# The last image of the first layer: attention with the values stationary, its statistics taken directly

## What was changed

For tiles 56 to 63 VectorE divides the exponentials by their row sum before the turn. These tiles are attended in four groups of two: the values are the stationary operand and the 256 columns of attention weights move, so that z comes out turned, channels on the partitions. The own image has no gram and no transposes of z; its u is made group by group (256 positions), copied to `u` in SBUF by ScalarE, and its mean and variance are taken by `bn_stats`. The statistics of the seven other images still come from the gram; both are joined by the formula for the mean and variance of two sets. The residual is added with u read from SBUF, after the joined statistics.

```diff
-VALUES_AT = {0: 4, 1: 5} | {n: n + A_LAG for n in range(BY_PE, TILES)}
+VALUES_AT = {0: 4, 1: 5} | {n: n + A_LAG for n in range(BY_PE, NT * OWN)}
...
+OTHERS = NT * OWN
+GROUPS = NT // 2
+GROUP_COLS = 2 * P
+OWN_AT = {j: OTHERS + A_LAG + 2 * j for j in range(GROUPS)}
+Z_TURNED_AT = {j: OWN_AT[j] + 1 for j in range(GROUPS - 1)}
+OWN_U_AT = {0: TILES, 1: TILES + 2, 2: TILES + 4}
+GRAM_BY_W_AT = TILES + 2
...
+        def parts_of(layer, n):
+            if layer == 1 or n < OTHERS:
+                return pt_hi[slot_of(layer, n)], pt_lo[slot_of(layer, n)]
+            group, i = divmod(n - OTHERS, 2)
+            return pair_hi[group % 2][:, i, :, :], pair_lo[group % 2][:, i, :, :]
...
+        pair_hi, pair_lo = (
+            (by_three[:, :, :].rearrange("p i (a c) -> p i a c", c=P), by_two)
+            for by_three, by_two in ((in_hi, pt_hi_own), (in_lo, pt_lo_own)))
+        def z_own_bank(j, c):
+            first = 0 if j == GROUPS - 1 else c * GROUP_COLS
+            return a_ps[:, c if j == GROUPS - 1 else j % 2, first:first + GROUP_COLS]
+        def own_u_bank(j, o):
+            first = 0 if j == GROUPS - 1 else o * GROUP_COLS
+            bank = s_ps[1][:, o, :] if j == GROUPS - 1 else m_ps[:, j % 2, :]
+            return bank[:, first:first + GROUP_COLS]
...
+            def attend_own(j):
+                last_tile = OTHERS + 2 * j + 1
+                hi, lo = pair_hi[j % 2], pair_lo[j % 2]
+                own_v = v[:, OWN % 2, :, :]
+                pe.wait_ge(pt_lo_pool[0], turned_by_dve(0, last_tile))
+                if j < 2:
+                    pe.wait_ge(z_added, OTHERS - 1 + j)
                 else:
...
+                    pe.wait_ge(z_own_lo, j if j == GROUPS - 1 else j - 1)
+                for c in range(KC):
+                    for m in range(NT):
+                        if j == 0 and c == 0 and m % 2 == 0:
+                            pe.wait_ge(v_lo_done, NT // 2 * OWN + m // 2 + 1)
+                        last = mm3(z_own_bank(j, c), own_v[:, m, rows(c)],
+                                   own_v[:, m, C + c * P:C + (c + 1) * P], hi[:, :, m, :],
+                                   lo[:, :, m, :], m == 0, m == NT - 1)
+                    if j == GROUPS - 1 or c == KC - 1:
+                        last.then_inc(own_attended, 1)
+            def own_u_part(j, o, k):
+                return mm3(own_u_bank(j, o), w0_hi[:, k, rows(o)], w0_lo[:, k, rows(o)],
...
+            def own_values(j):
+                if j == 0:
+                    pe.wait_ge(gram_added, OWN)
+                elif j == 2:
+                    pe.wait_ge(own_u_taken, 1)
+                elif j == GROUPS - 1:
+                    pe.wait_ge(others_step, 1)
+                if j == GROUPS - 1:
+                    for k in range(KC):
+                        pe.wait_ge(z_own_lo, j + 1 + k)
+                        for o in range(KC):
+                            last = own_u_part(j, o, k)
+                            if k == KC - 1:
+                                last.then_inc(own_u, 1)
+                    return
+                pe.wait_ge(z_own_lo, j + 1)
                 for o in range(KC):
                     for k in range(KC):
...
+                        last = own_u_part(j, o, k)
+                last.then_inc(own_u, 1)
...
             def gram_by_weights():
...
+                pe.wait_ge(gram_summed, 1)
+                for j in range(KC):
+                    for k in range(KC):
                         first = GRAM_SUM[k][j]
...
+                        last = mm(s_ps[0][:, j, 0:C], gram[:, first:first + P], w0_whole[:, k, :],
                                   k == 0, k == KC - 1)
...
+                    last.then_inc(gram_times_w, 1)
                 pe.wait_ge(z_mean_done, 1)
...
                 for o in range(KC):
                     for k in range(KC):
...
+                        last = mm(s_ps[1][:, 0, KC + o:KC + o + 1], w0_whole[:, k, rows(o)],
                                   z_mean[:, k:k + 1], k == 0, k == KC - 1)
                 last.then_inc(means, 1)
             def batch_moments():
...
+                pe.wait_ge(gram_weighed, KC)
+                for o in range(KC):
+                    for j in range(KC):
+                        last = mm(s_ps[1][:, 1, o:o + 1], gram_w[:, j, rows(o)], gram_mean[:, :],
...
-                for j in at_step(GRAM_OWN, g):
-                    gram_tile(OWN, j)
-                for i in at_step(TURN_Z, g):
-                    turn_z(i)
-            sum_z()
-            gram_by_weights()
-            batch_moments()
-            own_values(0)
-            own_values(1)
+                for j in at_step(OWN_U_AT, g):
+                    own_values(j)
+                for j in at_step(OWN_AT, g):
+                    attend_own(j)
+                if g == GRAM_BY_W_AT:
+                    sum_z()
+                    gram_by_weights()
+                if g == OWN_U_AT[2]:
+                    batch_moments()
+            own_values(GROUPS - 1)
             fold(1)
             fold_t_bias()
...
             def take_hi(layer, n):
-                if n >= SLOTS[layer]:
+                if layer == 0 and n >= OTHERS + 2 * 2:
+                    act.wait_ge(own_attended, (n - OTHERS) // 2 - 1)
+                elif layer == 0 and n >= OTHERS + 2:
+                    act.wait_ge(values[0], n - 3)
+                elif n >= SLOTS[layer] and not (layer == 0 and n == OTHERS + 1):
...
+            def take_z_own(j):
+                if j < GROUPS - 1:
+                    act.wait_ge(own_attended, j + 1)
+                    copy(z_own[:, 0, :, group_cols(j)],
+                         a_ps[:, j % 2, :].rearrange("p (k n) -> p k n", k=KC)).then_inc(z_own_hi, 1)
+                    return
+                for c in range(KC):
+                    act.wait_ge(own_attended, j + 1 + c)
+                    copy(z_own[:, 0, c, group_cols(j)], z_own_bank(j, c)).then_inc(z_own_hi, 1)
+            def take_own_u(j):
+                if j < GROUPS - 1:
+                    act.wait_ge(own_u, j + 1)
+                    copy(u[:, :, group_cols(j)],
+                         m_ps[:, j % 2, :].rearrange("p (k n) -> p k n", k=KC)).then_inc(own_u_taken, 1)
+                    return
+                act.wait_ge(own_stats, KC * GROUPS)
+                copy(u[:, :, group_cols(j)], s_ps[1][:, :, 0:GROUP_COLS]).then_inc(own_u_taken, 1)
...
+            def scale_own(n):
+                invert_sum(0, n)
+                dve.wait_ge(inv_sums[0], n + 1)
+                nc.vector.tensor_scalar(pexp[:, n % 2, :], pexp[:, n % 2, :],
+                                        inv_sum[:, n % NT:n % NT + 1], None, ALU.mult)\
+                    .then_inc(p_scaled, 1)
+                dve.wait_ge(p_scaled, n - OTHERS + 1)
             def turn_blocks(layer, n):
                 dve.wait_ge(exps[layer], n + 1)
+                if layer == 0 and n >= OTHERS:
+                    scale_own(n)
...
+            def weigh_gram():
+                for j in range(KC):
+                    dve.wait_ge(gram_times_w, j + 1)
+                    nc.vector.tensor_tensor(gram_w[:, j, :], s_ps[0][:, j, 0:C], w0_whole[:, j, :],
+                                            ALU.mult).then_inc(gram_weighed, 1)
+            def take_z_own_lo(j):
+                if j < GROUPS - 1:
+                    dve.wait_ge(z_own_hi, j + 1)
+                    less_hi(z_own[:, 1, :, group_cols(j)],
+                            a_ps[:, j % 2, :].rearrange("p (k n) -> p k n", k=KC),
+                            z_own[:, 0, :, group_cols(j)]).then_inc(z_own_lo, 1)
+                    return
+                for c in range(KC):
+                    dve.wait_ge(z_own_hi, j + 1 + c)
+                    less_hi(z_own[:, 1, c, group_cols(j)], z_own_bank(j, c),
+                            z_own[:, 0, c, group_cols(j)]).then_inc(z_own_lo, 1)
+            def add_own_stats(j):
+                if j < GROUPS - 1:
+                    dve.wait_ge(own_u_taken, j + 1)
+                for o in range(KC):
+                    if j == GROUPS - 1:
+                        dve.wait_ge(own_u, j + 1 + o)
+                    nc.vector.bn_stats(own_parts[:, o, j, :],
+                                       own_u_bank(j, o) if j == GROUPS - 1 else u[:, o, group_cols(j)])\
+                        .then_inc(own_stats, 1)
...
+            def take_others():
+                dve.wait_ge(means, 1)
+                nc.vector.tensor_copy(bn_mean[:, :], s_ps[1][:, 0, KC:2 * KC]).then_inc(bn_step, 1)
+                dve.wait_ge(bn_step, 1)
+                nc.vector.tensor_scalar(others_mean[:, :], bn_mean[:, :], B / OWN, None, ALU.mult)\
+                    .then_inc(bn_step, 1)
+                dve.wait_ge(bn_step, 2)
+                nc.vector.tensor_tensor(others_sq[:, :], bn_mean[:, :], others_mean[:, :], ALU.mult)\
+                    .then_inc(bn_step, 1)
+                dve.wait_ge(bn_step, 3)
```

(135 more changed lines are left out.)

26 lines of the change are left out of this document (4 added, 22 removed).

## The program it belongs to

```python
# layer 0, x: (8, 256, 32, 32), n = 1024 positions
relation = softmax(einsum('bni,bim->bnm', q, k) / dist, axis=-1)
y = einsum('bnm,bmo->bno', relation, v)           # values
u = einsum('oc,bchw->bohw', Wu, y)
mean, var = u.mean((0, 2, 3)), u.var((0, 2, 3))   # over all eight images
x1 = relu((u - mean) * rsqrt(var + eps) * gamma + beta + x)
# layer 1, one image at a time
h = group_norm(x1) * w + b
q, k, v = split(qkv_w @ h + qkv_b)
out = x1 + proj_w @ (v @ softmax(q.T @ k * scale).T) + proj_b
```

## Where the time went without the edit

| what | us |
|---|---|
| three runs | 403.90, 404.69, 444.31 (median 404.69) |
| the profiled execution's own time | 404.89 |
| its span on the slowest core | 403.1 |
| spans of the eight cores | 400.0 to 403.1 |
| PE busy in the span | 390.3 (97%) |
| DVE busy | 311.6 (77%) |
| ACT busy | 243.8 (60%) |
| POOL busy | 242.1 (60%) |

### Its profile

One profiled execution on the slowest core, in us unless ns is written; L12 is line 12 of the kernel. 1 busy time (PEld: TensorE's weight loads), 2 busy tenths in 40 slices (PEclk: granted clock), 3 DMA queues, 4 the chain that ended last, 5 costly groups with the idle time before them and its releaser, 6 DMA issues.

```text
span 403.1 us, 7114 instructions; the slowest of 8 cores (400.0 to 403.1 us)
## 1 busy us (share of the span) xinstructions
PE 390.3 (97%) x2564; PEld 348.8 (87%) x2564; DVE 311.6 (77%) x607; ACT 243.8 (60%) x392; POOL 242.1 (60%) x141
## 2 busy tenths in 40 slices
PE   8788999999999999999999999999998999999996
PEld 7467889989997998899899979999988987888996
DVE  1579999798887988797888869788855468687853
ACT  2584785777577676757775766677554225335651
POOL 0363899897788869678968878599546010012430
PEclk9899999999999999999999999999999999999999
DMA  7838759748856975796498656746654000034542
GB/s 187 296 91 212 217 135 288 213 108 243 234 136 133 264 203 132 171 231 189 106 251 235 141 123 151 203 110 147 151 164 106 0 2 2 1 70 94 125 114 69
DMA packets 48978, 60.96 MB, mean 151 GB/s; under 512 B 5424, under 2 KB 43824, under 8 KB 48560
## 3 DMA queue, kind: packets, MB, share of 16 engines
q1 hardware_dynamic: 48368, 59.99, 58.4%
q10 hardware_dynamic: 576, 0.52, 0.4%
HBM read 19.60 MB, written 1.05 MB: 51 GB/s over the span
## 4 chain that ended last, share of the span: by engine, by line
PE 68%; DVE 14%; DMA 7%; ACT 4%; issue 4%; SPq 3%; POOL 0%; DVEq 0%; ACTq 0%
PE a_ps L410 37%; PE s_ps L410 15%; PE m_ps L410 14%; DMA pt<-turned 4%; DVE turned L1010 4%; DVE pexp L983 3%; DMA tok<-x_tok_dram 3%; SPq L310 2%; DVE neg_max L1264 1%; ACT pexp L813 1%; PE s_ps L563 1%; DVE z_sum L1043 1%; ACT pt_hi L762 1%; ACT pexp L891 1%; DVE kt L949 1%
## 5 line engine op out<-in xcount | busy, mean ns | idle before, releaser
L1329 POOL TENSOR_TENSOR pt_lo<-pt,pt_hi 128x1024 fp32r<-128x1024 f32 (+2 forms) x48 | 110.0, 2292 | 79.0 <-ACT pt_hi L762 78.9
L410 PE MATMUL a_ps<-v,pt_hi 128*128 128x256 f32 x752 | 137.4, 283 | 2.1 <-DVE z_sum L1043 1.2
L410 PEld LDWEIGHTS a_ps<-v,pt_hi 128*128 128x128 f32 x752 | 119.0, 191 | 6.3 <-issue 1.9
L410 PE MATMUL a_ps<-v,pt_lo 128*128 128x256 f32 x376 | 106.1, 282 | 0.0
L813 ACT ACTIVATE pexp<-pexp,neg_max 128x1024 f32<-128x1024 f32 x64 | 73.6, 1150 | 52.0 <-DVE neg_max L988 50.7
L1010 DVE STREAM_TRANSPOSE turned<-pexp 128x1024 f32<-128x1024 f32 x69 | 96.4, 1397 | 4.1 <-ACT pexp L891 3.8
L983 DVE CUSTOM_DVE_ANT_0 pexp<-s_ps,fixed 128x1024 f32<-128x1024 f32 x63 | 76.5, 1215 | 10.1 <-PE s_ps L410 10.0
L410 PE MATMUL s_ps<-kt,qs 128*128 128x512 f32 x256 | 76.9, 422 | 3.7 <-DVE pt_lo L949 1.3
L410 PEld LDWEIGHTS a_ps<-v,pt_lo 128*128 128x128 f32 x376 | 71.7, 191 | 0.0
L762 ACT ACTIVATE pt_hi<-pt 128x1024 fp32r<-128x1024 f32 (+4 forms) x55 | 51.3, 944 | 28.9 <-DMA pt<-turned 28.7
L1329 POOL TENSOR_TENSOR in_lo<-pt,in_hi 128x1024 fp32r<-128x1024 f32 x21 | 50.5, 2406 | 26.4 <-ACT in_hi L762 26.4
(11 more groups left out here) (145 smaller groups left out, 488.9 us busy)
## 6 DMA issues: line engine op xcount, KB each, us to landing
pt<-turned SPq DMA_DIRECT2D x272, 128.0 KB, 2.7
tok<-x_tok_dram SPq DMA_DIRECT2D x16, 512.0 KB, 6.4
x_raw<-x_dram SPq DMA_DIRECT2D x14, 512.0 KB, 5.3
kt<-kt SPq DMA_DIRECT2D x6, 512.0 KB, 5.6
x_raw<-x_dram SPq DMA_DIRECT2D x4, 256.0 KB, 6.1
tok<-qkv_w_dram SPq DMA_DIRECT2D x1, 768.0 KB, 8.2
out_dram<-u SPq DMA_DIRECT2D x3, 256.0 KB, 2.2
fixed<-consts_dram SPq DMA_DIRECT2D x1, 576.0 KB, 12.4
```

Of the source, the lines that this page charges most:

```text
L410: return nc.tensor.matmul(o, a, b, start=start, stop=stop)
L1329: nc.gpsimd.tensor_tensor(by_quadrants(pt_lo, layer, n, part), by_chunks(layer, n, part), by_quadrants(pt_hi, layer, n, part).bitcast(F32) ...
```

## Timing with the edit

The kernel now needs 3.0% more time.

The changed kernel takes 416.63 us (median of four runs, 415.98 to 417.47) against 404.69 us before (403.90 to 405.11): ratio 1.0296, 95% interval 1.0269 to 1.0324, slower by 12 us. Executions in which the cores of one die showed a lower granted clock throughout, such as the 444.31 us of the kernel before, are left out of every time and ratio here. The profiled execution spans 415.6 us on its slowest core, 410.3 to 415.6 us over the eight.

What follows compares the result with a forecast made beforehand. TensorE was taken to set the pace in the own image's stretch. It saves about 6.8 us, 6.0 us is given back, net -0.8 us; division and vanished waits roughly cancel with a small gain: 403.6 us, range 400.5 to 408.0.

Steps and rivals of the forecast that it cites:

- TensorE loses 6.8 us of work: Own image's stretch: without eight gram tiles (3.3 us) and eight groups of four transposes (3.5 us), TensorE ends about 6.8 us earlier.
- Some 6.0 us are given back behind the last matmul: Behind the last matmul of u: 2.7 us to the scale plus 5.6 us residuals and statistics, 8.3 us against 2.3 before.
- The division costs 1.1 us a tile, of which buffering hides a part, and this and the waits that vanish roughly cancel: VectorE, own image's steps: 0.46 us fits idle time, 0.6 us a step delays weights up to 2.5 us; small gain left.
- TensorE's longer idle time may lower its clock: Before layer 1: TensorE, idle some 7 us, starts at a lower clock; with late weights about 413 us, slower-by-over-2% chance 0.04.
- weights that come late: Own image's early groups: weights reach TensorE late; named with the lower clock as strongest way to be slower, about 413 us.

## Looking back

### Why the prediction was wrong

The prediction was 403.6 us, no change that counts; the kernel took 416.6 us, 12 us more than before.

**The main cause.** The change takes about 6.8 us of matmuls from TensorE and pays with three things that come to more. First, the own image's statistics and residual now stand in a row behind the last matmul: from its end to the group averages 9.8 us instead of 3.1 (medians of the eight cores). Second, TensorE is idle 7.3 us of these, its granted clock falls from 2.4 to 1.2 GHz, and the first projection of layer 1 starts another 2.95 us later, with 0.75 us lost behind it. Third, the division of the exponentials makes VectorE late, so TensorE waits 4.1 to 6.9 us for weights and buffers in the own image's steps; the stretch up to the last u is 59.05 us against 59.2, as long as before, though there is less to do. Each was tested in a kernel of its own: with the own image left out of the batch statistics and the first half's residual moved ahead of the last u the changed kernel took 410.7 us, with TensorE's idle time filled by matmuls on constant data 413.7, without the division 411.2.

Point by point:

- *TensorE loses 6.8 us of work.* Borne out: without the division the stretch up to the last u was 54.9 us, 4.3 less than before, with 2.6 us of waits still in it where before there were none, so some 6.9 us less at work (4.3 + 2.6).
- *Some 6.0 us are given back behind the last matmul.* The mechanism was right, the size 0.7 us short: 6.7 us. From the last matmul to the scale it took 2.65 us, 2.7 were forecast; from the scale to the last statistics 6.4 us, 5.6 were forecast. The residual's instructions kept their price (741 against 750 ns). But the scale was ready at 336.4 us and the relu began only at 337.94: GpSimd's two small instructions for the shift took 0.70 and 0.58 us beside VectorE's residual, whose two inputs now lie in SBUF, where they had taken 0.19 us each.
- *The division costs 1.1 us a tile, of which buffering hides a part, and this and the waits that vanish roughly cancel.* This step failed. It left out a wait between two engines. Alone a division takes 0.75 us, less than forecast; one that starts within a GpSimd instruction ends about 0.55 us behind it, and the eight take 1.66 us in the mean and 2.88 at worst. The six steps from the scaling of tile 57 to that of tile 63 grew from 25.1 to 30.1 us. Put alone into the kernel before, the division made it slower by 8.7 us (412.84). A VectorE instruction of nearly the same bare length without the wait cost 2.6 us in the changed kernel, the division 5.4. Nor was there a gain to cancel it: before, TensorE had no wait over 0.1 us in this stretch on seven of the eight cores. And even without the division 2.6 us of waits stood there that the sum had at nothing, most of them for a transfer queued behind the load of layer 1's weights. The Trainium skill, in "SBUF — State Buffer", section "Who interferes with whom", has a pair of ports shared by VectorE and GpSimd, held by whichever starts first to the end of its instruction; `tensor_scalar` is among the operations that can take it. The division's six waits agree; the `bn_stats` rows of 0.69 us show no such wait. By the same section an instruction of VectorE with two inputs in SBUF contends with GpSimd's reads; the 0.70 and 0.58 us above agree.
- *TensorE's longer idle time may lower its clock.* This was named as the way to be slower, with about 413 us and a small chance, and stood outside the sum. It happened on all eight cores; with the idle time filled the kernel was 2.95 us faster. So the sum lacked 3 us that the prediction itself had thought of. The other part of that sentence, weights that come late, happened as well.

With those terms the medians add up: -0.15 in the first stretch, +6.7, +2.95, +0.75 is 10.3 us. Slowest core against slowest core the spans differ by 12.5 us: 10.6 in the last three stretches, 0.6 in the first, and 1.4 ahead of it, since the scaling of tile 57 starts at 272.9 us instead of 271.5. No division has run by then. Over the eight cores that start lies between 269.6 and 271.5 us before and between 269.8 and 273.3 after, and what moves it is open. On three of the eight cores TensorE's clock also fell for some microseconds between 300 and 307 us, but not on the slowest.

### What to carry to other kernels

Before work moves from behind running matmuls, where it is hidden, to the place after the last one, add up its row of dependent instructions, and add what TensorE's clock loses if nothing runs meanwhile: here 6.7 us and 3.7 us against 6.8 us of matmuls saved. An instruction put on VectorE next to a busy GpSimd should be priced with GpSimd's instruction lengths, not its own. And where only 0.46 us of a 3.88 us step is idle on an engine, more work than that is already a delay: 0.69 us added, without any wait for GpSimd, made the steps 4.16 us. Compare the work added with the slack first.

### What the runs showed of the hardware

- A `tensor_scalar` of 128x1024 fp32 within SBUF takes 0.75 us on VectorE alone and up to 2.88 us beside GpSimd, and the profile counts the wait as busy. GpSimd waits in its turn: its 128x512 subtraction took 1.75 us behind a division, 1.29 us otherwise.
- GpSimd's multiplication and subtraction of 128x2 for the shift took 0.70 and 0.58 us beside a VectorE instruction with two inputs in SBUF, 0.19 us each otherwise.
- `bn_stats` of 512 columns in SBUF takes 0.69 us whether GpSimd runs or not.
- With the own image left out of the statistics TensorE's clock fell to 1.2 GHz within 0.8 us of the end of the second of two waits, 1.51 and 1.88 us long, with 4.1 us between them that held the last u, a fold and one-column matmuls. In the kernel before it stayed at 2.4 GHz with one wait of 0.58 us there, and with the idle time filled it stayed there with waits of 0.74 and 0.97 us.
- ScalarE's copy with a scale over 128x1024 fp32 took 1.15 to 1.16 us in the own image's steps, with GpSimd running or not.
